# Attention with 64-row score pairs, a second operand set, and expert mixing moved inside the attention stage

### What is the reference?

```python
x = x + 0.5 * ffn(layernorm(x))      # two routed experts per token, mixed by their weights, and shared units
# attention: H = 16 heads, hd = 16, S = 512, B = 4
qkv = layernorm(x) @ Wqkv.T + b_qkv
scores = einsum("bqhd,bkhd->bhqk", q, k) / sqrt(hd) + alibi[None, :, None, :]
scores = where(causal, scores, -1e9)
ctx = einsum("bhqk,bkhd->bqhd", softmax(scores), v).reshape(B, S, D)
x = x + ctx @ Wout.T + b_out
x = x + 0.5 * ffn(layernorm(x))
```

### What was edited?

Every score matmul now takes one half of the rows (63 for the maxima, 64 for the exponentials). A matmul for the maxima of one head and one for the exponentials of a head on the other half are issued next to each other, and a mask is added by two 64-row matmuls for each diagonal square. The order of pieces is turned: the longest comes first. There are two sets of `kx` and `qx`, taken in turn by the batches. The operands of a batch's first unit are loaded while the batch before it is in its first unit, those of the second unit after the peaks of the running batch's second unit are placed. Tokens are turned at the end of the batch before the previous one. In the last unit of the last batch the late scores of a head pair with the early scores of the next, and a group of context matmuls moves between them. The mixing of expert outputs for chunks 1 to 3 moves from the end of the FFN into attention. The device loop is unrolled.

```diff
-PEAK_ROW = P - 1
+PEAK_ROW = P // 2 - 1
...
+def mix_tokens(dve, nc, tokens, both, weights, mixed_upto, mix_done, tokens_done):
+    for i in range(TT):
+        nc.vector.scalar_tensor_tensor(tokens[:, i, :], both[:, i, 0:D], weights[:, 0, i:i + 1], tokens[:, i, :],
+                                       ALU.mult, ALU.add).then_inc(mix_done, 1)
+    for i in range(TT):
+        dve.wait_ge(mix_done, mixed_upto + i + 1)
+        last = nc.vector.scalar_tensor_tensor(tokens[:, i, :], both[:, i, D:2 * D], weights[:, 1, i:i + 1],
+                                              tokens[:, i, :], ALU.mult, ALU.add)
+    last.then_inc(tokens_done, 1)
...
-                for c in range(NCH):
-                    mix(c)
+                for c in range(1 if first else NCH):
...
-        kx = [sb(f"kx{u}", [P, UH, S], F32R) for u in range(2)]
-        qx = [sb(f"qx{u}", [P, 2 * UH, S], F32R) for u in range(2)]
+        kx = [[sb(f"kx{v}{u}", [P, UH, S], F32R) for u in range(2)] for v in range(2)]
+        qx = [[sb(f"qx{v}{u}", [P, UH, S], F32R) for u in range(2)] for v in range(2)]
...
-        PIECES = (((0, 0), (1, 256)), ((2, 0),), ((3, 0),))
+        PIECES = (((3, 0),), ((2, 0),), ((0, 0), (1, 256)))
...
-            with eng.Fori(0, B - 2) as b:
-                body(b, 2)
-            body(B - 2, 1)
-            body(B - 1, 0)
+            for b in range(B):
+                body(b, min(B - 1 - b, 2))
...
             def _(sp):
+                for c in range(1, NCH):
+                    sp.dma_start(landing_of(c), mixed[c * 2 * S:(c + 1) * 2 * S, :]
+                                 .rearrange("(i p w) d -> p i (w d)", p=P, w=2)).then_inc(landed[c - 1], 16)
...
                     if ahead:
-                        for u in range(2):
-                            sp.wait_ge(extended[u], (b + 1) * EXTEND)
-                        store(b + 1)
-                        sp.wait_ge(split_stored, (b + 2) * STORED)
-                        sp.wait_ge(late_scores, b * H + U2)
-                        extend(0)
-                        sp.wait_ge(late_scores, b * H + H)
-                        extend(1)
+                        store_and_extend(b + 1)
+                        sp.wait_ge(peak_placed, (b * 2 + 2) * PLACED)
+                        extend_second(b + 1)
...
+                def add_masks(*places):
+                    last = {}
+                    for h in range(2):
+                        for t, out, which in places:
+                            last[t] = pe.matmul(out, ident_b[half_of(t), h, :], mask_b[half_of(t), h, which, :], start=False,
+                                                stop=h == 1, skip_group_check=True)
+                    return last
...
+                def both_early(b, s, u, q, k):
+                    for n in range(2):
+                        i = TT - 1 - n
+                        bank = wait_ring(u, q, len(PIECES) * k + n)
+                        if n == 0:
+                            wait_early(b, s)
+                        max_score(u, q, k, bank, i, 0)
+                        exp_score(b, s, n)
+                        last = add_masks(max_diagonal(k, bank, i, 0), exp_diagonal(s, n))
+                        last[k % 2].then_inc(piece_done, 1)
+                    last[s % 2].then_inc(early_scores, 1)
+
+                def both_late(b, s, u, q, k):
+                    n = 2
+                    bank = wait_ring(u, q, len(PIECES) * k + n)
+                    wait_late(b, s)
+                    for m, (i, col) in enumerate(PIECES[n]):
+                        max_score(u, q, k, bank, i, col)
+                        exp_score(b, s, 2 + m)
+                    for m, (i, col) in enumerate(PIECES[n]):
+                        last = add_masks(max_diagonal(k, bank, i, col), exp_diagonal(s, 2 + m))
+                    last[k % 2].then_inc(piece_done, 1)
+                    last[s % 2].then_inc(late_scores, 1)
...
                     for k in range(U2):
-                        max_scores(1, b * 2 + 1, k, ALL[:-1])
                         if k + 1 < U2:
-                            scores_early(b, k + 1)
-                        max_scores(1, b * 2 + 1, k, ALL[-1:])
-                        if ahead and k < KD + 4:
-                            preparation(b + 1, k, turn_tokens, project)
+                            both_early(b, k + 1, 1, b * 2 + 1, k)
+                        else:
+                            max_scores(1, b * 2 + 1, k, 0)
+                            max_scores(1, b * 2 + 1, k, 1)
                         if k + 1 < U2:
-                            scores_late(b, k + 1)
+                            both_late(b, k + 1, 1, b * 2 + 1, k)
+                        else:
+                            max_scores(1, b * 2 + 1, k, 2)
+                        if ahead and k < 4:
+                            project(b + 1, k)
...
+                        if b == 0 and k == 1:
+                            mix(3)
+                            dve.wait_ge(tokens_done, 3)
```

More of the change, by code:

```diff
@@ L285, in ffn @@
         sum_done = sem("sum_done")
-        taken = [whole.enter_context(nc.semaphore(f"{tag}taken{i}")) for i in range(TAKES)]
-        put_back = [whole.enter_context(nc.semaphore(f"{tag}put_back{i}")) for i in range(PUTS)]
+        taken, put_back = dma_sems
         bx_turned = sem("bx_turned")
@@ L380, in ffn, with signalled @@
         QKV = (PIECES, PIECES + 1)
+        def signalled(j, slots):
+            earlier = 0 if first else len(range(j % slots, NB, slots))
+            return 16 * (earlier + j // slots)
         def split_after(n):
@@ L493, in _ @@
                     nc.gpsimd.tensor_scalar(tri_b[:, 0, :], apart[:, :], 0.0, None, ALU.is_gt).then_inc(made, 1)
+                if first:
+                    for t in range(2):
+                        for h in range(2):
+                            own, source = slice(t * P // 2, (t + 1) * P // 2), slice(h * P // 2, (h + 1) * P // 2)
+                            pool.dma_start(ident_b[own, h, :], ident_in[source, :]).then_inc(masks_loaded, 16)
+                            pool.dma_start(mask_b[own, h, :, :], maskq_in[source, :, :]).then_inc(masks_loaded, 16)
                 for n in range(FIRST_PIECES):
@@ L944, in split_block_hidden @@
                                             hid_hi[0:HALF_FF, j % 2, 0:D].bitcast(F32), ALU.subtract).then_inc(bhlo_done, 1)
[L946 to L959, removed]
                 if first:
@@ L1025, in _ @@
                                                 ALU.subtract).then_inc(attn_lo, 1)
-                for c in range(NCH):
-                    mix(c)
-                    if first and c == 0:
+                for c in range(1 if first else NCH):
+                    dve.wait_ge(mixed_loaded[c], 16)
+                    dve.wait_ge(sum_done, NCH)
+                    own = slice(c * TT, (c + 1) * TT)
+                    mix_tokens(dve, nc, x[:, own, :], landing_of(c).rearrange("p (a b) -> p a b", b=2 * D),
+                               weight[:, :, own], c * TT, mix_done, tokens_done)
+                    if first:
                         dve.wait_ge(tokens_done, 1)
@@ L1112, in attention @@
         x_done = sem("x_done")
+        landed = [sem(f"landed{c}") for c in range(1, NCH)]
+        mix_done = sem("mix_done")
+        tokens_done = sem("tokens_done")
         BANK_EARLY = (0, 2)
@@ new lines, in extend, with store_and_extend @@
+                def extend(b, u, t):
+                    feats = slice(UH * HD * u, UH * HD * (u + 1))
+                    rows = slice((P // 2) * t, (P // 2) * t + ALIBI_ROW)
+                    for dst, n in ((kx[b % 2][u][rows], 2 + t), (qx[b % 2][u][rows], t)):
+                        sp.dma_start(dst.bitcast(F32), extended_qk[b % 2, n, feats].rearrange("(h d) g c -> (d g) h c", d=HD))\
+                            .then_inc(extended[u], 16)
+                def store_and_extend(b):
+                    if b >= 2:
+                        sp.wait_ge(late_scores, (b - 1) * H)
+                    for t in range(2):
+                        for p in (2 * t, 2 * t + 1):
+                            store(b, p)
+                        sp.wait_ge(split_stored, (b * 4 + 2 * t + 2) * STORED)
+                        if b < 2 and t == 0:
+                            sp.wait_ge(aug_loaded[b][0], 6 * 16)
+                        extend(b, 0, t)
@@ L1197, in body, with extend_second @@
+                def extend_second(b):
+                    if b < 2:
+                        sp.wait_ge(aug_loaded[b][1], 6 * 16)
+                    for t in range(2):
+                        extend(b, 1, t)
+                store_and_extend(0)
+                extend_second(0)
                 def body(b, ahead):
                     if ahead:
-                        for u in range(2):
-                            sp.wait_ge(extended[u], (b + 1) * EXTEND)
-                        store(b + 1)
@@ L1277, in save_context @@
```

(73 more changed lines are left out.)

301 lines of the change are left out of this document (168 added, 133 removed).

### What did one profiled run look like?

How to read it: one execution, slowest core, us unless ns; L and a number is a source line. 1 busy time by engine, 2 the same in 40 slices (tenths; PEclk the granted TensorE clock), 3 DMA queues, 4 the chain that set the end, 5 groups by cost and what they waited for, 6 DMA issues and landing times. The chain is left out here.

```text
span 769.9 us, 12412 instructions
## 1 busy us (share of the span) xinstructions
PE 606.9 (79%) x4106; PEld 486.0 (63%) x4106; DVE 409.7 (53%) x1016; ACT 291.8 (38%) x691; POOL 273.2 (35%) x253
## 2 busy tenths in 40 slices
PE   3899689999224678799789979898489985999960
PEld 3688478899113455566466737664378875999950
DVE  6638534544376657455654536470582592444426
ACT  3362236555101044335342435256145331555530
POOL 4373777777127100100100000000046448777740
PEclk9999979999658789899989998999769996999985
DMA  8430233533527716151705270500043201333328
GB/s 240 152 88 20 64 96 104 170 105 104 211 69 227 123 38 184 29 83 53 181 11 83 83 165 1 84 1 2 27 121 103 57 10 56 103 103 104 103 81 315
DMA packets 50597, 76.18 MB, mean 99 GB/s; under 512 B 6528, under 2 KB 28896, under 8 KB 50528
## 3 DMA queue, kind: packets, MB, share of 16 engines
q1 hardware_dynamic: 42352, 54.74, 26.9%
q0 software_dynamic: 7808, 20.61, 8.7%
q10 hardware_dynamic: 384, 0.13, 0.1%
HBM read 46.23 MB, written 29.10 MB: 98 GB/s over the span
## 5 line engine op out<-in xcount | busy, mean ns | idle before, releaser
L1531 DVE TENSOR_REDUCE peak<-psum 128x1 f32<-128x128 f32 (+3 forms) x256 | 112.2, 485 | 87.0 <-PE psum L1349 82.6
L1346 PE MATMUL psum<-kx,qx 127*128 127x256 f32 (+2 forms) x256 | 89.7, 410 | 15.8 <-DMA qx<-extended_qk 14.7
L1268 ACT ACTIVATE probs<-psum 128x896 f32<-128x896 f32 x64 | 58.7, 917 | 54.8 <-PE psum L1373 54.7
L1370 PE MATMUL psum<-qx,kx 128*128 128x512 f32 (+1 forms) x128 | 45.0, 435 | 24.1 <-DMA qx<-neg_peak 20.6
L449 POOL TENSOR_TENSOR b_wglo<-raw,b_wghi 128x704 fp32r<-128x704 f32 x1 | 1.7, 1684 | 173.8 <-ACT b_wghi L517 173.8
L1346 PEld LDWEIGHTS psum<-kx,qx 127*128 127x128 f32 x256 | 47.0, 205 | 18.8 <-issue 14.9
L1231 POOL TENSOR_TENSOR x<-x,bo 128x1024 f32<-128x1024 f32 (+1 forms) x4 | 9.4, 2340 | 131.6 <-DVE xt L166 131.6
L117 PE MATMUL psum<-b_eguhi,b_xnlo 128*128 x156 | 49.2, 357 | 3.1 <-issue 1.6
L117 PE MATMUL psum<-a_eguhi,a_xnlo 128*128 x156 | 49.0, 356 | 3.2 <-issue 1.8
L1349 PE MATMUL psum<-mask_b,ident_b 128*128 128x128 bf16 x256 | 49.7, 236 | 0.0
L1399 PE MATMUL psum<-probs,vx 128*32 128x128 f32 (+3 forms) x512 | 38.3, 449 | 1.7 <-DVE peak L1531 1.7
(11 more groups left out here) (352 smaller groups left out, 1860.6 us busy)
## 6 DMA issues: line engine op xcount, KB each, us to landing
extended_qk<-qkhi SPq DMA_DIRECT2D x32, 256.0 KB, 2.3
kx<-extended_qk SPq DMA_DIRECT2D x16, 384.0 KB, 8.7
qx<-extended_qk SPq DMA_DIRECT2D x16, 384.0 KB, 10.3
extended_qk<-qklo SPq DMA_DIRECT2D x16, 256.0 KB, 2.0
raw<-in_wg SPq DMA_DIRECT2D x16, 176.0 KB, 2.5
raw<-in_wu SPq DMA_DIRECT2D x16, 176.0 KB, 2.6
raw<-in_wd SPq DMA_DIRECT2D x16, 176.0 KB
x<-in_x SPq DMA_DIRECT2D x4, 512.0 KB, 6.6
```

What stands on the lines that cost most here:

```text
L1268: nc.scalar.activation(pr[:, off[0]:off[2]], psum[:, BANK_EARLY[s % 2]:BANK_EARLY[s % 2] + 2, :] .rearrange("p a c -> p (a c)")[:, 0:off[2 ...
L1346: pe.matmul(psum[:, bank, col:col + keys], qx[u][0:PEAK_ROW, t * UH + j, i * P:(i + 1) * P], kx[u][0:PEAK_ROW, j, 0:keys], start=col == 0, ...
L1370: pe.matmul(psum[:, bank + i, 0:S - i * P], keys(i), queries(i), start=True, stop=False, skip_group_check=True)
L1531: last = nc.vector.reduce_max(peak[:, at:at + 1], psum[:, ring[m % len(ring)], col:col + (i + 1) * P], AX_X)
```

### What were the times without the change?

| what | value |
|---|---|
| median of 3 runs | 773.02 us (771.66 to 774.13) |
| the profiled execution, its own time | 771.69 us |
| its span | 769.9 us, mean granted TensorE clock 0.897 |
| PE (TensorE matmul) busy | 606.9 us, 79% |
| DVE (VectorE) busy | 409.7 us, 53% |
| ACT (ScalarE) busy | 291.8 us, 38% |
| POOL (GpSimd) busy | 273.2 us, 35% |
| PE and DVE busy in the 20 us from 340 | 18.50 and 11.78 us, clock 1.00 |
| PE and DVE busy in the 20 us from 300 | 12.47 and 9.56 us, clock 0.83, DMA share 0.51 |

### Faster or slower?

Change in run time: -2.5%.

The changed kernel takes 753.58 us (median of 4 runs, 750.96 to 754.94) against 772.34 us for the kernel before; the ratio is 0.9751, with a 95% interval of 0.972 to 0.9783. It is faster by 19 us, less than half of the 41 us forecast, and 753.58 lies just inside the range of 712 to 754.

What follows compares the result with a forecast made beforehand. TensorE was taken to set attention's pace before the change and VectorE after it. Savings of 18 + 8 + 13 + 3 + 2 less 3 gave 41 us, so 773 - 41 = 732 us, range 712 to 754 us.

Steps and rivals of the forecast that it cites:

- Matmuls on the two 64-row halves overlap: In attention scoring: 64-row pairs overlap as 32-column context matmuls do, so some 24 matmuls at 0.07 take about 1.6 us.
- All 56 steps would fall to VectorE's pace, 18 us: In 7 batch halves with both scorings: 56 steps near 2.0 us, each 0.33 us less, 18 us saved.
- projections would cost half in the slack, 8 us: In three batch halves: projections of about 1.5 us each cost perhaps half as much on VectorE, saving another 8 us.
- the 2.33: TensorE's time in us before the change for scoring one head for its maximum and one for its exponentials.
- 4 x 0.485: VectorE's four reductions of a head in attention, taken as 1.94 us, the pace expected for the scoring loops.
- The peak row's wait would shrink by 13 us: Four waits of 20.6 us in all, laid to 8 operand transfers issued at the same moment; moving them saves 13 us.
- The last unit would save 2 us: Late contexts of the last batch, moved into slack, give 2 us.
- Mixing would bring 6 us and give 3 back: FFN mixing moved: three quarters of one stage's half saves 6 us; the third mix returns 3 us on limiting VectorE.
- the first operands would come 3 us late: First operand wait of 14.7 us in attention may grow by 3 us behind three landing loads.
- The rival, no overlap and 780 us: Scoring halves do not overlap; 8 extra mask matmuls add 0.4 us to 56 steps, about 780 us; chance of slower 0.04.

### Why was the prediction right in direction and wrong in size?

A batch has two stretches of eight steps. In a step one head is scored for its exponentials and one for its maxima, and VectorE reduces the maxima. The first stretch also holds the next batch's projections, in three batches, and its maxima go through two PSUM banks in turn; those of the second stretch, which three batches have, go through three. This was so before the change too.

**The main cause of the 19 us: the peak row no longer waits behind the operand loads, some 20 us, and the matmuls on the two halves of the rows overlap, some 9 us, less 10 us given back.** These are times of the two traces, which differ by 21 us. Ahead of the second stretch of the first three batches TensorE had waited 6.5, 6.8 and 4.6 us for the peak row. These waits are gone, and the pieces of the trace that held them are 12.3 us shorter. The second stretches themselves, with their contexts, fell from about 22.3 to 16.7 us, 16.8 us in all. Some 7.5 us of that is the clock (an estimate from their first two steps, 6.1 to 6.7 us behind the wait against 3.8 at full clock): each had begun at a clock of 0.50, at its lower level of 1.2 GHz, and now runs at 1.00 throughout. The other 9 us are shorter steps, 2.09 us before and 1.59 now, both at full clock. The start of attention gave 1.4 us, and 10.2 us were given back (5.0 in the first stretches, 4.6 in the last unit, 0.6 between). With the loads alone put back ahead of the peak row the kernel took 765.4 us, and with the overlap across heads alone taken away 829.3 us: the gain needs both.

**Matmuls on the two 64-row halves overlap: right.** Two 512-column scores start at 357.33 and end together. With the same instructions issued a whole head at a time, a step went to 2.37 us, each second stretch from 14.1 to 19.2 us at the same full clock, and the kernel took 829.3 us. The Trainium skill, "TensorE: Matmul & The Clock Gate", Part 3, "The mechanism", says that matmuls whose tiles lie on different row groups of the array run at once; by that rule, the trace agrees, with the two scores of a pair within 0.03 us of each other in the steps behind the first.

**All 56 steps would fall to VectorE's pace, 18 us, and projections would cost half in the slack, 8 us: this is the step that failed.** It held for the 24 steps of the second stretches, where the steps gave some 9 us for their share of 7.9. Even there both ends were off: the step had been 2.09 us, as the 2.33 was read from a first stretch, and it came to 1.59 where 2.0 was forecast, as 4 x 0.485 counts the overlap of neighbouring reductions twice (32 reductions kept VectorE busy for 12.9 us, 1.6 a head). That the two errors nearly cancel is luck. For the other 32 steps and the projections some 18.6 us were forecast and 5.0 us were lost: the first stretches of batches 1 to 3 gained 0.9 us together, and that of batch 0 took 5.9 us more, at a clock of 0.74 instead of 0.94 and with a mix inside. What stopped the gain is the ring of two banks: TensorE, done sooner, waits for a reduction to free a bank, and VectorE waits while TensorE projects. A step with a projection took 3.66 us against 3.82 before, and in the last batch, which has none, 2.05 against 2.24, so the projection costs its full 1.6 us and not half. With a third bank in the last batch's first stretch alone, its scoring fell from 17.7 to 14.1 us at the same clock. With two banks in the second stretches as well, a second stretch rose from 14.1 to 17.7 us at the same clock and a step to 2.05 us, and the kernel took 771.9 us, no faster than before the change; 11 of these 18 us are the banks, and the rest came with a lower clock. Comparing each engine's busy sum took for granted that both could run on without the other; with two banks they can't.

**The peak row's wait would shrink by 13 us: right in the mechanism, low in size.** The wait itself fell by 17.6 us, from 20.6 to 3.0. Of this 12.3 us are left in the span, as the context matmuls beside it took longer in two batches (6.2 instead of 4.5 us, at a clock of 0.73 instead of 1.00), and a pause of 0.8 us stayed in each. That the wait had also held down the clock of the stretch behind it was no term of the sum. Four transfers stood ahead of each row, not eight. With these four moved back to just ahead of the peak row, 10.8 us of that wait returned, the second stretches took 15.3 to 16.5 us at a clock of 0.80 to 0.89, and the kernel took 765.4 us. The row's transfer took 9.6 us to landing in the median before and 1.9 after, and up to 9.7 again with the loads moved back. The Trainium skill, "DMA: Bandwidth & Descriptors", "Issuing engines are not separate DMA queues", says that transfers issued from ScalarE and SyncE run on the same 16 engines and interleave; the runs agree, as the peak row is issued by ScalarE and waited behind SyncE's loads.

**The last unit would save 2 us: wrong,** it took 20.6 us instead of 16.0. In the trace a head's late scores are tied to the next head's early ones, so that TensorE waits 0.77 us and ScalarE 0.28 us in each step of 1.65 us (1.34 before), and the context matmuls left ScalarE idle for 2.91 us. The clock fell too, to 0.65 in part. With the old order put back the unit took 21.2 us at a clock of 0.68, so the two causes aren't told apart.

**Mixing would bring 6 us and give 3 back; the first operands would come 3 us late: about right in sum, wrong in place.** Attention began 7.2 us sooner, but its first operands held it back by 5.8. The first batch's first stretch then grew by 5.9 us, at a clock of 0.74 instead of 0.94. Moving two mixes ahead of it left the kernel at 752.7 us.

**The rival, no overlap and 780 us,** didn't come true. Without overlap across heads the same instructions took 829.3 us, part of it at a lower clock (0.79 instead of 0.94 in the first stretches with projections). In the second stretches, at full clock, the 16 mask matmuls instead of 8 cost about 2.37 - 2.09 = 0.28 us a step, where the rival had 0.4 (the order of the pieces differs too).

### What carries over to other kernels?

When two engines share a ring of PSUM banks, their busy sums bound a step only if the ring is deep enough: here a third bank was worth 3.6 us in eight steps (17.7 to 14.1), and without it the time won on TensorE was lost as waits. Ask of each stretch how many banks the ring has and what else sits in the banks. And look at what is issued just ahead of a small transfer that everything waits for: with four loads put back ahead of it the kernel was 12 us slower (765.4 against 753.6), part of it by the lower clock behind the wait. Take the time of a step from the stretch that it is used for, and at a known clock: here the same step was 2.33 us in one stretch and 2.09 in the other.

### What did the runs show of the hardware that was not expected?

- Matmuls on the other half of the rows need not be neighbours in the program. With the maxima of each piece issued ahead of the exponential scores, the other half's 512-column score was issued behind a score and its two masks; it is recorded as starting at 387.45 us, with that score (387.47) and ahead of the masks (387.79). The same section of the Trainium skill's "TensorE: Matmul & The Clock Gate" says that matmuls start and end in program order; these records don't show that for the two halves, and here the measurement decides, with the reserve that the ends of matmuls are modelled. With four masks between, the pairs were gone.
- The granted clock moved where the instructions did not. The last batch's first stretch has the same 192 matmuls and ran at 1.00 in the changed kernel (17.7 us) and at 0.55 with the pieces apart (28.2 us for the stretch with its end, against 18.4), where TensorE was busy 26.2 of the 28.2 us; with whole heads apart it ran at 0.53, busy 35.6 of 36.8 us. A busy TensorE did not keep the clock at its higher level of 2.4 GHz. What lowered it, the runs don't show.
